# Second layer's experts: sixteen shared blocks before the routed ones, and the pairs combined behind the last block

### What is the reference?

```python
def swiglu(h):
    g = jnp.minimum(h[..., ::2], LIMIT)
    l = jnp.clip(h[..., 1::2], -LIMIT, LIMIT)
    return g * jax.nn.sigmoid(ALPHA * g) * (l + 1.0)
logits = xt @ gate_w.T
scores = jax.nn.softmax(logits.astype(jnp.float32), axis=-1)
biased = scores + gate_b.astype(jnp.float32)
idx = jax.lax.top_k(biased, TOP_K)[1]                  # TOP_K = 2 of E = 8
weights = jnp.take_along_axis(scores, idx, axis=-1) * ROUTE_SCALE
...
y = jnp.einsum('etf,edf->etd', swiglu(h1 * h3), w2) + b2[:, None, :]   # h1 = x w1 + b1, h3 = x w3 + b3
routed = jnp.einsum('te,etd->td', cw, y)
sh = swiglu((xt @ sw1.T + sb1) * (xt @ sw3.T + sb3))
return routed + (sh @ sw2.T + sb2)
...
x = x + gb * _L1_ffn_ref(h, ...)
```

### What does the change do?

The shared blocks all run first, and the routed ones follow without a break. A routed block's first-layer biases are selected by four small matmuls and one ScalarE copy instead of by six VectorE operations. Weights are asked for five blocks ahead and rows six ahead, from before the first routed block on. The running counts of the tokens are made in quarters and joined. The gathered pairs are weighted by ScalarE and summed by TensorE in PSUM behind the last block, and VectorE adds the eight sums to the shared results. The gather has four semaphores in its ring instead of eight.

```diff
-    NW, NX, NY, NGOT = 5, 4, 4, 8
+    NW, NX, NY, NGOT = 5, 4, 4, 4
...
-    SHARED_FIRST, SELECT_AT, IN_LOOP, EVERY = 11, 4, 8, 2
-    ORDER = ([("shared", i) for i in range(SHARED_FIRST)] + [("routed", m) for m in range(NROUTED)]
-             + [("shared", i) for i in range(SHARED_FIRST, NSHARED)])
+    SHARED_FIRST, SHARED_THEN = 16, 0
+    SLOTS_AHEAD = NX + 2
+    SEEDED = SHARED_FIRST
+    SELECT_AT = 2
...
+    ORDER = (shared(0, SHARED_FIRST) + routed(0, RB[0]) + shared(SHARED_FIRST, SHARED_FIRST + SHARED_THEN)
+             + routed(RB[0], NROUTED) + shared(SHARED_FIRST + SHARED_THEN, NSHARED))
...                                                      (SyncE)
-            load_slots(0)
+            for m in range(NW):
+                load_weights(m)
+            for m in range(SLOTS_AHEAD):
+                load_slots(m)
             for m in range(NROUTED):
-                if m + 1 < NROUTED:
-                    load_slots(m + 1)
-                load_weights(m)
-                if m >= AFTER:
-                    store(m - AFTER)
-            for m in range(NROUTED - AFTER, NROUTED):
+                if m + NW < NROUTED:
+                    load_weights(m + NW)
                 store(m)
+                if m + SLOTS_AHEAD < NROUTED:
+                    load_slots(m + SLOTS_AHEAD)
...                                                      (ScalarE)
+                    if n == SELECT_AT + 1:
+                        act.wait_ge(spots_ps, 2)
+                        A.copy(b1_sel[:, :, :].rearrange("p c m -> p (c m)"), XT[0][:, 0:4 * NROUTED])\
+                         .then_inc(sel_ready, 1)
...
+            for k in range(NT):
+                act.wait_ge(got_in[k % NGOT], 32 * ring(k, NGOT))
+                for r in range(2):
+                    A.activation(got[:, 2 * k + r, :], got[:, 2 * k + r, :], ACT.Copy, scale=wt[:, r, k:k + 1])\
+                     .then_inc(weighted, 1)
...                                                      (VectorE)
-            def select_biases():
-                mine = done[:, :, :, :].rearrange("p s n e -> p (s n) e")
-                chain(v.tensor_tensor(mine, ...
-                for c in range(4):
-                    chain.add(v.tensor_tensor(bprod[:, :, c, :], mine, ...
-                v.tensor_reduce(bsel[:, :, :], bprod[:, :, :, :], AX.X, ALU.add).then_inc(eid_ready, 1)
...
-            def combine(k):
-                dve.wait_ge(got_in[k % NGOT], 32 * ring(k, NGOT))
-                for r in range(2):
-                    v.scalar_tensor_tensor(acc[:, k, :], got[:, 2 * k + r, :], wt[:, r, k:k + 1], acc[:, k, :],
-                                           ALU.mult, ALU.add).then_inc(combined, 1)
...
             def finish(j):
                 ts = slice(j * TPB, (j + 1) * TPB)
+                dve.wait_ge(summed, j + 1)
+                chain(v.tensor_tensor(acc[:, ts, :], acc[:, ts, :],
+                                      pm[SUMS_IN[j]][:, :].rearrange("p (q e) -> p q e", q=TPB), ALU.add))
...
-                k = combine_at.get(n)
-                if k is not None:
-                    dve.wait_ge(y_taken, shared_at[k // HALVES] + 1)
-                    combine(k)
...                                                      (TensorE)
+            def select():
+                pe.wait_ge(eid_ready, 2)
+                for c in range(4):
+                    last = mm(XT[0][:, c * NROUTED:(c + 1) * NROUTED],
+                              b1_rows[:, :].rearrange("e (p c) -> e c p", c=4)[:, c, :], mine[:, :],
+                              start=True, stop=True)
+                last.then_inc(spots_ps, 1)
...
+            for j in range(NBLK):
+                if SUMS_IN[j] == 6:
+                    pe.wait_ge(y_taken, N)
+                for q in range(TPB):
...
+                    for r in range(2):
+                        pe.wait_ge(weighted, 2 * k + r + 1)
+                        last = mm(bank, ident[:, :], got[:, 2 * k + r, :], start=(seeded and r == 0), stop=(r == 1))
+                last.then_inc(summed, 1)
```

More of the change, by code:

```diff
@@ L34 @@
 ALPHA = 1.702
-PARTS = 2
-PT = NT // PARTS
 SLOTS = 2 * P
@@ L41 @@
 NSHARED = NB * SEQ // SLOTS
-RB = 2 * PT * P // SLOTS + NE1 - 1
-NROUTED = PARTS * RB
-MOST = PT * P // SLOTS
+QT = 8
+QUARTERS = NT // QT
+PART_QUARTERS = (2, 2)
+PARTS = len(PART_QUARTERS)
+PT = [QT * q for q in PART_QUARTERS]
+T0 = [sum(PT[:s]) for s in range(PARTS + 1)]
+RB = [2 * t * P // SLOTS + NE1 - 1 for t in PT]
+R0 = [sum(RB[:s]) for s in range(PARTS + 1)]
+NROUTED = R0[PARTS]
+MOST = max(PT) * P // SLOTS
+PART_OF = [s for s in range(PARTS) for _ in range(RB[s])]
 class Chain:
@@ L1267, in experts1 @@
     WCOLS = 5 * P
-    NW, NX, NY, NGOT = 5, 4, 4, 8
+    NW, NX, NY, NGOT = 5, 4, 4, 4
     N = NSHARED + NROUTED
-    AFTER = NW
-    SHARED_FIRST, SELECT_AT, IN_LOOP, EVERY = 11, 4, 8, 2
-    ORDER = ([("shared", i) for i in range(SHARED_FIRST)] + [("routed", m) for m in range(NROUTED)]
-             + [("shared", i) for i in range(SHARED_FIRST, NSHARED)])
+    SHARED_FIRST, SHARED_THEN = 16, 0
+    SLOTS_AHEAD = NX + 2
+    SEEDED = SHARED_FIRST
+    SELECT_AT = 2
+    shared = lambda lo, hi: [("shared", i) for i in range(lo, hi)]
+    routed = lambda lo, hi: [("routed", m) for m in range(lo, hi)]
+    ORDER = (shared(0, SHARED_FIRST) + routed(0, RB[0]) + shared(SHARED_FIRST, SHARED_FIRST + SHARED_THEN)
+             + routed(RB[0], NROUTED) + shared(SHARED_FIRST + SHARED_THEN, NSHARED))
     place_of = {b: n for n, b in enumerate(ORDER)}
@@ L1285, in experts1 @@
         W = [sb(f"w1_{p}", [P, WCOLS]) for p in range(NW)]
-        ball = sb("b1_all", [P, NALL, 4])
-        bsel = sb("b1_sel", [P, NROUTED, 4])
-        bprod = sb("b1_prod", [P, NROUTED, 4, NE1])
+        b1_shared = sb("b1_shared", [P, 4])
+        b1_rows = sb("b1_rows", [NE1, 4 * P])
+        b1_sel = sb("b1_sel", [P, 4, NROUTED])
+        owni = sb("owni", [P, 1], I32)
+        own = sb("own", [P, 1])
+        mine = sb("mine", [NE1, NROUTED])
         gw = sb("gw1", [P, NE1])
@@ L1296, in experts1 @@
         fulls = sb("fulls", [P, MOST])
-        numberi = sb("numberi", [P, RB], I32)
-        number = sb("number", [P, RB])
+        numberi = sb("numberi", [P, max(RB)], I32)
+        number = sb("number", [P, max(RB)])
         expi = sb("expi", [P, NE1], I32)
@@ L1305, in experts1 @@
         chosen = sb("chosen", [P, NT, NE1])
-        upto = [sb(f"upto{i}", [P, PARTS, PT + 1, NE1]) for i in range(2)]
+        upto = [sb(f"upto{i}", [P, QUARTERS, QT, NE1]) for i in range(2)]
         top = sb("top1", [P, NT])
@@ L1319, in experts1 @@
         pos = sb("pos", [P, 2, NT], U32)
-        done = sb("done", [P, PARTS, RB, NE1])
-        eidf = sb("eidf", [P, PARTS, RB])
-        eid = sb("eid", [P, PARTS * RB], I32)
+        done = sb("done", [P, NROUTED, NE1])
+        eidf = sb("eidf", [P, NROUTED])
+        eid = sb("eid", [P, NROUTED], I32)
         acc = sb("acc1", [P, NT, P])
@@ L1344, in experts1 @@
         ll_raw, ll_ready, gl_ready, a_ready = sem("ll_raw"), sem("ll_ready"), sem("gl_ready"), sem("a_ready")
-        y_ready, y_taken, combined = sem("y_ready1"), sem("y_taken"), sem("combined")
-        x_final, stored = sem("x_final"), sem("stored")
+        y_ready, y_taken, sel_ready = sem("y_ready1"), sem("y_taken"), sem("sel_ready")
+        weighted, summed, x_final, stored = sem("weighted"), sem("summed"), sem("x_final"), sem("stored")
         norm = Normed(nc, sb, keep["norm_sems"], 2, keep, 1, 1, hT, pm[0:2], "z")
         XT, G1, L1, G3, L3, Y = pm[0:2], pm[2], pm[3], pm[4], pm[5], pm[6:8]
-        SPOTS = pm[6]
+        SPOTS, COUNTS = pm[6], pm[7]
+        SUMS_IN = (2, 3, 4, 5, 0, 1, 6, 7)
         block = ctx.enter_context(nc.Block())
-        CONSTS = 6
-        STEPS = PT.bit_length() - 1
+        CONSTS = 7
+        STEPS = QT.bit_length() - 1
         def ring(m, n):
@@ L1362, in bias @@
         def bias(n, c):
-            kind, i = ORDER[n]
-            return ball[:, NE1, c:c + 1] if kind == "shared" else bsel[:, i, c:c + 1]
+            kind, m = ORDER[n]
+            return b1_shared[:, c:c + 1] if kind == "shared" else b1_sel[:, c, m:m + 1]
         @block.sync
@@ L1369, in _ @@
             for dst, src in ((gw[:, :], d["gw1"]), (gb[:, :], d["gb1"].to_broadcast([P, NE1])),
-                             (b2[:, :], d["b2"]), (ball[:, :, :], d["eb1"].rearrange("e p c -> p e c"))):
+                             (b2[:, :], d["b2"]), (b1_shared[:, :], d["eb1"][NE1, :, :]),
+                             (b1_rows[:, :], d["eb1"][0:NE1, :, :].rearrange("e p c -> e (p c)"))):
                 sp.dma_start(dst, src).then_inc(w_in, 16)
@@ L1380, in load_weights, with rows @@
                   .then_inc(routed_in[m % NW], 16)
+            def rows(t, m):
+                s = PART_OF[m]
+                lo = (m - R0[s]) * SLOTS
+                return t[s][lo:lo + SLOTS, :].rearrange("(o p) e -> p o e", o=HALVES)
             def load_slots(m):
```

(149 more changed lines are left out.)

16 lines of the change are left out of this document (8 added, 8 removed).

### What does the profiler show before the change?

The page is one execution under the profiler, slowest core; times in us unless marked ns, Lnnn a source line. Parts: engine busy times, 40 slices in busy tenths (PEclk is TensorE's granted clock), DMA queues, the critical chain, the costliest instruction groups (busy, mean ns, idle before and its releaser), DMA issues. The chain is left out here.

```text
span 1785.4 us, 41566 instructions
## 1 busy us (share of the span) xinstructions
PE 1430.6 (80%) x15014; PEld 982.1 (55%) x15014; DVE 1327.4 (74%) x3609; ACT 909.9 (51%) x2099; POOL 617.0 (35%) x586
## 2 busy tenths in 40 slices
PE   1267777776749748999999999999999983779990
PEld 0167767766744324555555555555555553558870
DVE  5699999999577855666676666667666668658886
ACT  1455555555321123666666666666666651337660
POOL 3396667665012232611111111111111003274346
PEclk7678888888859869999999999999999996689995
DMA  1310000000000001211111111111111000038962
GB/s 72 97 40 2 1 1 1 1 1 1 6 6 1 8 12 19 43 29 26 26 27 31 30 30 31 30 31 29 28 31 32 8 12 12 11 98 230 248 173 88
DMA packets 146372, 71.53 MB, mean 40 GB/s; under 512 B 95218, under 2 KB 131588, under 8 KB 146052
## 3 DMA queue, kind: packets, MB, share of 16 engines
q1 hardware_dynamic: 141508, 60.62, 15.2%
q0 software_dynamic: 4096, 8.40, 1.6%
q10 hardware_dynamic: 576, 0.07, 0.0%
HBM read 38.11 MB, written 18.35 MB: 32 GB/s over the span
## 5 line engine op out<-in xcount | busy, mean ns | idle before, releaser
L1178 DVE TENSOR_REDUCE ntop<-score 128x1 f32<-128x512 f32 x512 | 317.8, 683 | 251.9 <-PE score L1059 251.9
L1137 ACT ACTIVATE prob<-score,ntop 128x512 f32<-128x512 f32 x512 | 317.3, 688 | 268.5 <-DVE ntop L1178 268.5
L391 ACT ACTIVATE hist<-zp 128x168 f32<-128x168 f32 (+1 forms) x768 | 224.4, 313 | 171.1 <-DVE zp L359 170.4
L1095 PE MATMUL turned<-ident,prob 128*128 128x128 f32 x2048 | 268.3, 279 | 1.8 <-DVE probT L1121 1.8
L441 PEld LDWEIGHTS py<-hist,diagC 128*128 128x128 f32 x2048 | 262.3, 214 | 0.0
L441 PE MATMUL py<-hist,diagC 128*128 128x128 f32 x2048 | 262.0, 296 | 0.0
L1059 PE MATMUL score<-ks,qs 64*128 64x512 f32 x1024 | 255.5, 617 | 0.0
L1095 PEld LDWEIGHTS turned<-ident,prob 128*128 128x128 f32 x2048 | 218.9, 141 | 49.0 <-issue 28.1
L411 POOL TENSOR_TENSOR xb<-xc,Bm 128x1024 f32<-128x1024 f32 x128 | 244.9, 1952 | 1.3
L354 DVE TENSOR_TENSOR gp<-hist,Ap 128x168 f32<-128x168 f32 (+1 forms) x768 | 229.8, 329 | 14.7 <-POOL xb L411 14.7
L359 DVE TENSOR_TENSOR zp<-gp,xb 128x168 f32<-128x168 f32 (+1 forms) x768 | 233.0, 333 | 0.0
(11 more groups left out here) (293 smaller groups left out, 1574.3 us busy)
## 6 DMA issues: line engine op xcount, KB each, us to landing
w<-in_ew SPq DMA_DIRECT2D x46, 320.0 KB, 3.6
tb<-in_table SPq DMA_DIRECT2D x64, 127.1 KB
sorted_h<-nought SPq DMA_DIRECT2D x2, 2944.0 KB, 17.1
xs<-sorted_h SPq DMA_DIRECT2D x46, 128.0 KB, 3.4
sorted_y<-ysb SPq DMA_DIRECT2D x46, 128.0 KB, 3.5
rel_q<-q_sb SPq DMA_DIRECT2D x256, 8.0 KB
ks<-k_sb SPq DMA_DIRECT2D x32, 128.0 KB
key_q<-q_sb SPq DMA_DIRECT2D x248, 8.0 KB
```

The costliest lines, as they stand in the source:

```text
L391: nc.scalar.activation(hist[:, par, u, lo:hi], zp[j][:, 0:hi - lo], ACT.Tanh)\
L1095: last = nc.tensor.transpose(turned_ps[BANK[e]][:, j * P:(j + 1) * P], prob[G % 2][e][:, j * P:(j + 1) * P], ident[:, :])
L1137: nc.scalar.activation(prob[G % 2][e][:, :], score_ps[r][:, :], ACT.Exp, bias=ntop[:, G % 2, e:e + 1]).then_inc(prob_ready, 1)
L1178: v.tensor_reduce(ntop[:, G % 2, e:e + 1], score_ps[r][:, :], AX.X, ALU.max, negate=True)\
```

### How fast was the old version?

| what | us |
|---|---|
| time, median of 3 runs (range) | 1787.48 (1786.32 to 1789.9) |
| profiled execution, its own time | 1787.14 |
| its span | 1785.4 |
| scatter, line 1427, 64 indirect DMAs | 64.8 busy |
| gather, line 1436, 64 indirect DMAs | 63.3 busy, 77.0 idle before them |
| DVE busy, 1682 to 1732 us | 46.06 of 50 |
| PE busy, 1583 to 1590 us (shared blocks) | 7.00 of 7, granted clock 1.00 |
| PE, 1573 to 1577 us (shared blocks) | 4.00 of 4, granted clock 0.50 |
| DMA engines, 1646 to 1682 us (routed blocks) | 0.88 busy, 235 GB/s |
| last scaling and addition, lines 1622 and 1624 | 0.69 each |

### What was predicted before the run?

Shared blocks were taken as bound by TensorE, routed ones by VectorE at about 2.5 us, then store and gathers. Gathers start 6.7 us earlier, the end costs 1.2 more: net -5.5 to -6 us, giving 1781.5 us, range 1775 to 1788.

### What happened to the run time?

The edit hardly moved the run time (+0.47%).

The changed kernel is slower: a median of 1794.46 us (1790.78 to 1801.2, 10 runs) against 1786.31 us (1785.66 to 1789.9, 10 runs) on the same chip; the ratio is 1.0047, 95% interval 1.0032 to 1.0062. The profiled execution took 1800.43 us, 6 us above the median, with a span of 1798.7; so its distances to the kernel before are larger than the measured 8.2 us.

The account below looks back on a forecast made before the run.

Parts of the forecast that it names:

- weights, which are now asked for during the shared blocks: In the routed part, earlier requests for weights remove about 1.5 us of waits.
- The combinations in the loop: In the routed part, bound by VectorE, eight pair combinations of 0.73 us each go, saving 5.9 us.
- Five blocks of 3.39 us against the selection and the wait for the scatter: Before the first routed gate, five more blocks (17 us) replace bias selection on VectorE and scatter wait: 1.5 us lost.
- the selection's matmuls: Before the first routed gate, four small matmuls for the biases add 1 us.
- The forecast's case for a slower kernel: TensorE's clock falls over sixteen shared blocks, five no longer hidden, and routed pace stays 2.6 us: 1792 us; slower 0.10.
- the price of selection on VectorE: Fourth to tenth shared block took 27.0 us, not 20.3, because VectorE selects biases there: 6.7 us.
- The tail, behind the last routed block: After the last landing, two ScalarE scalings, a matmul and a third VectorE pass replace two VectorE operations: 1.2 us more.
- The gathers were no fewer: Behind the last routed block, the gathers are neither fewer nor shorter, 40 us in all.
- The last block's way to its store: From the last routed gate to its store: 4.5 us instead of 5.9, without another block's work between.

### Why was the prediction wrong?

The forecast was 1781.5 us, 6.0 us under the 1787.48 us known then; the kernel became 8.2 us slower (1794.46 against 1786.31 us).

**Main cause.** Two parts of the change cost it, and each was undone alone and both together. SyncE asks for a routed block's rows one block later than before, behind the store of block m instead of ahead of it: with this one number undone the ratio to the kernel before fell from 1.0047 (1.0032 to 1.0062) to 1.0015 (1.0003 to 1.0027), which is 5.7 us and clear of the noise. Five shared blocks moved from behind the routed ones, where the gathers hid them, to the front: with only the order undone the ratio fell to 1.0023 (1.0002 to 1.0043), 4.3 us. That interval alone would allow no difference, but undoing the order on top of the rows took off the same again. With both undone the ratio was 0.9990 (0.9970 to 1.0009), 10.2 us less than the changed kernel, so they add, and nothing of the slowdown is left.

**The step that failed first: the rows.** The forecast took "weights, which are now asked for during the shared blocks" as a gain of 1.5 us and put the rows' place in SyncE's queue at nothing, without a reason. Only the first loads are asked for early. Behind them each request waits for its turn in the one queue, and there the median distance from the request for rows to the transposition that uses them fell from 5.1 to 3.5 us, with loads that take 3.0 to 5.3 us. TensorE waited 34 times for rows, 18.7 us in sum of overlapping counts; before, never. The routed part grew from 120.8 to 123.4 us, where 114.0 were forecast (its own two terms, 5.9 and 1.5 us off 120.8, would give 113.4).

**The combinations in the loop.** The forecast said that taking eight additions of pairs out of the loop (0.73 us each) shortens the routed part by 5.9 us, since VectorE bounds it. With rows in time again the part took 119.5 us against 120.8 before, a gain of 1.2 us; and putting eight pairs back in a kernel without them lengthened it by 1.1 us, although VectorE worked 4.8 us more. VectorE was not the only limit. When it gets faster, TensorE's waits for weights grow, from 7.0 to 12.1 us in that pair of kernels. Between such waits TensorE itself had no idle time: in the kernel before it was busy 17.55 us of the 17.55 from 1647.99 to 1665.54, seven routed blocks at 2.5 us without a pair among them, with VectorE busy 15.58. Which of the two sets the pace there was not tried.

**The shared blocks.** Five blocks of 3.39 us against the selection and the wait for the scatter: 1.5 us were forecast to be lost from the first shared gate to the first routed one. Where TensorE stayed at full clock there (three profiles of kernels with 16 blocks first) this stretch took 53.8 us against 51.3 before, 2.5 more; the selection's matmuls took 2.06 us, not 1. With 7 us at half clock it took 56.9, and in the changed kernel's profile, with 13.7 us, 60.1. The forecast's case for a slower kernel, at a chance of 0.10 and 1792 us, named this fall of the clock, and a routed pace of 2.6 us (measured 2.7); it did not see the late rows. The forecast also booked 6.7 us of the kernel before as the price of selection on VectorE, though the clock was at half from 1571.4 to 1578.3 in the same stretch; an estimate of its share, half of those 6.8 us, is 3.4 us. How much of the changed kernel's median is the clock wasn't separated.

**The tail, behind the last routed block.** The forecast added 1.2 us for the longer way from the last landing of a gather to the last addition. That way did grow, by 1.6 us (3.9 against 2.3), but from the landing to the end of the span it took 8.4 us in both kernels, and in the six others profiled: the term was worth nothing. The gathers were no fewer, as forecast, and 0.7 us slower (45.9 against 45.2 us from the last store to the last landing). The last block's way to its store took 4.5 us, as forecast too, though the forecast gave no working for that number.

**What stays open.** Why the clock falls at 1561 us, in the middle of steady work, in some executions and not in others, isn't settled; of seven profiles with the same instructions up to there four show it. In the changed kernel's profile it is worth about 6 us, and the runs of that kernel spread over 10 us. Whether the last 3 us of the routed part (117.2 us at best, 114.0 forecast) are held by the DMA engines (share 0.83 to 0.85) or by the moment of the requests isn't either. The selection, the counting and the gather's ring of four semaphores were never undone one by one.

### What carries over to other kernels?

A prefetch distance says nothing until it is turned into the order of one queue: write down, for the steady state, which waits stand ahead of each request, and compare the time from request to use with the longest load, not the median. When two limits lie within some per cent of each other, work taken from one engine is worth what the other limit leaves, here about a fifth (1.1 of 5.9 us). Work that stands behind the last dependency, under transfers that take their time anyway, is nearly free: with the five shared blocks there, the stretch from the last routed gate to the last landing took 51.0 and 51.5 us, in kernels that add the pairs in the same way but without the five 50.4 to 50.7. Moved to the front, it must be paid for by a wait that it fills. And an addition to the last steps costs only if the end of the kernel moves with it; here it didn't.

### What did the runs show of the hardware?

- TensorE's granted clock fell to half (1.2 GHz) during unbroken work, about 10 us after it had risen (in the changed kernel 1551.1 to 1561.3 us), and stayed there 7 to 14 us or didn't fall at all, in kernels with the same instructions up to that point. In the changed kernel this was 0.8 us behind the selection's eight small matmuls, which stand in the kernels without the fall too. With 16 shared blocks first, the stretch to the first routed gate took 53.8 us without such a fall, 56.9 with 7 us of it, 60.1 with 13.7.
- An idle time of 6.1 us in front of the first routed block sent the clock to half, and full work brought it back only after some 22 us (1597.0 to 1619.5). In the kernel before, after 7.0 us idle, it was back after about 5 us (1597.5 to 1602.2). The kernel with both parts undone ran at 1782.5 to 1785.2 us in seven runs and at 1794.2 to 1795.4 in three, and the profiled one of the three had the late return (1622).
- Eight fp32 matmuls with 8 rows and 46 columns (the selection) took 2.06 us in all at full clock, 0.40 us each with overlap; one with 128 rows and 256 columns took 0.38 us.
- From the landing of the last gathered pair to the end of the span it took 8.4 us in all eight profiles, whether 2.3 or 3.9 us of it went into the last additions.
